# A time-mix and MLP kernel: G's rank product and mix beside decay's products, and steps in another order

## The chip, the cores and the metric

The kernel runs on the 8 cores of one Trainium2 chip, each on two of the sixteen sequences; nothing passes between cores. The time is the device time in microseconds of the slowest core. All arithmetic is in float32, apart from the first MLP product, which is made of three products of rounded parts.

## The reference

Per sequence of 512 tokens and 256 channels, both branches read the same normalised x (`xn`) and are added to x:

```python
xs = jnp.pad(x, ((0, 0), (1, 0), (0, 0)))[:, :-1]
xx = xs - x
xxx = x + xx * time_maa_x
m = jnp.tanh(xxx @ time_maa_w1).reshape(Bc, Tc, 5, TM_DIM)
m = jnp.einsum('btfe,fec->fbtc', m, time_maa_w2)      # mw, mk, mv, mr, mg
xg = x + xx * (time_maa_g + mg)                       # likewise xw, xk, xv, xr
r = xr @ W_r ; k = xk @ W_k ; v = xv @ W_v
g = jax.nn.silu(xg @ W_g)
w = time_decay + jnp.tanh(xw @ time_decay_w1) @ time_decay_w2
# per head: y_t = r_t (S + u k_t v_t);  S = S * exp(-exp(w_t)) + k_t v_t
return group_norm(y) * g @ W_o
# and the MLP: silu(layernorm(xn) @ dequant(fc1) + b1) @ dequant(fc2) + b2, half of it added
```

The rank product gives 5 x 32 columns; G's are the last 32. Decay's hidden width is 64.

## The kernel before

Channels lie on the partitions, tokens along the free dimension. A core's 1024 tokens are four units of 256 tokens. For each unit the steps are: normalise and turn x (`xn_turn`), subtract the shifted tokens (`shift`), the rank product with its tanh (`rank`), the five mixes (`mixes` for V, W, K, R by four 32-row parts of the array together, `mix_g` for G alone), their bias on ScalarE (`mix`), the scaling by xx on VectorE (`scale_mix`) and the addition of xn. That addition is VectorE's for units 0 and 1 (`add_early`) and a GpSimd DMA that adds in memory for units 2 and 3 (`add_xn`). Then come the projections (`project`), decay's two products (`decay_rank`, `decay_out`) with a tanh between, the pair levels and scores (`levels`, `scores`, `inside_first`, `inside_last`), the state contributions of blocks of 8 tokens (`rises`, `odd_rises`, `even_rises`), the scan over the blocks (`scan`), four products of state and receptance (`times_r`) and their sums on TensorE (`sum_y`). Last are the group norm (`group_var`, `inverse`, `deviation`, `group_rstd`), the gate and the output (`output_mlp` with 16 fc2 records, `output_mix`). The MLP's first product is `mlp_in` in four pieces a unit, its inputs are split by `split_z`.

Every engine runs its own list of steps, written out by hand at the end of its block. The stage loop `for s in range(1, UNITS - 1)` works on the projections of unit n = s + 1, the state of unit s and the output of unit q = s - 1. PSUM is a ring of seven banks; `tiles()` writes down in which order TensorE fills them, and TensorE waits for the reader of the tile seven back (`bank_free`). A tile's readers wait on the count of filled tiles. GpSimd's queue carries the first layer-norm arithmetic (`layer_norms`), which follows VectorE's `moments`, and then the additions. SP's queue loads x in three parts, the weights between them, and stores the output.

The rank product, the mix of G and decay's first product before:

```python
for name, cols in zip(RANKS, (slice(0, P), slice(P, MIX * TM))):
    fill(name, n, sum_of(half(0), [(w1_sb[:, c, cols], xxx[:, c]) for c in range(CT)]))
...
fill("mg", n, [p for a in range(CT) for p in sum_of(half(a), [
    (w2g_sb[:, a * P:(a + 1) * P], m_sb[0:TM, 1])])])
...
fill("td", n, sum_of(half(0), [(dw1_sb[:, c], mixed[W_][:, c]) for c in range(CT)]))
```

One float32 product stands in the profile as two records.

## Time and profile before

| | us |
|---|---|
| median of 3 runs | 206.8 (206.58 to 207.29) |
| profiled execution, its time | 205.77 |
| its longest span (core 7) | 204.0 |
| spans of the cores | 201.6 to 204.0 |
| busy on core 7: TensorE, VectorE, ScalarE, GpSimd | 181.5, 155.1, 115.4, 27.6 |

The span runs from the first to the last instruction of a core. The engines are PE (TensorE; PEld its weight loads), DVE (VectorE), ACT (ScalarE), POOL (GpSimd), SP (the queue of the DMAs). In a timeline each row gives the start, the length from the first start to the last end, the engine, the line, the tiles as out<-in, the count, and in brackets the idle time before with what ended it. Matmul records overlap, so their durations don't add up. An entry like 128*64 is the used part of the array, rows by columns.

### The profile page before, as it was taken

What the parts mean: (1) busy time and instruction counts of PE and PEld (TensorE: products, weight loads), DVE (VectorE), ACT (ScalarE), POOL (GpSimd) and SP (SyncE); (2) the same over time, 40 slices, a digit from 0 to 9 for tenths busy, and PEclk for the clock granted to TensorE, in tenths of its full rate; (3) what the DMA queues carried; (4) which work ended last, traced back from release to release, by engine and by line L of the source; (5) the groups of instructions that cost most, each with busy time, mean ns of one, the idle gap of its engine ahead of it and who ended that gap; (6) DMA issues with size and microseconds to landing.
All of it is one profiled execution on the core that took longest, in us unless ns stands there. A gap on an engine that the chain in (4) does not pass through costs nothing.

```text
span 204.0 us, 4056 instructions; the slowest of 8 cores (201.6 to 204.0 us)
## 1 busy us (share of the span) xinstructions
PE 181.5 (89%) x1610; PEld 134.5 (66%) x1610; DVE 155.1 (76%) x264; ACT 115.4 (57%) x233; POOL 27.6 (14%) x66
## 2 busy tenths in 40 slices
PE   7478699999799459999999998999999993999993
PEld 6342567577577136896677777967778792866872
DVE  3462999999999497999999397899862899941512
ACT  2345278899962807888770559679523779200100
POOL 3562830000000000560000005600000000000000
PEclk9997599999999966999999999699999998599999
DMA  4899800000000000294000102940000100000101
GB/s 126 198 305 289 282 6 2 2 0 3 0 3 0 0 3 0 33 162 68 0 2 3 51 2 32 161 71 0 0 3 11 40 3 0 3 0 0 56 0 51
DMA packets 8837, 10.05 MB, mean 49 GB/s; under 512 B 913, under 2 KB 8433, under 8 KB 8689
## 3 DMA queue, kind: packets, MB, share of 16 engines
q1 hardware_dynamic: 6098, 7.17, 11.9%
q0 software_dynamic: 2720, 2.62, 9.0%
q8 instruction: 13, 0.21, 0.4%
q14 instruction: 6, 0.05, 0.1%
HBM read 6.12 MB, written 1.05 MB: 35 GB/s over the span
## 4 chain that ended last, share of the span: by engine, by line
PE 39%; DVE 8%; ACT 7%; issue 2%; DVEq 0%
PE ring L648 15%; PE ring L461 8%; PE y_ps L619 4%; DVE z_buf L1294 4%; PE ring L654 4%; PE ring L550 2%; PE ring L591 2%; ACT vx L908 2%; ACT mixed L852 1%; DVE start L1284 1%; ACT y L967 1%; DVE fc_sb L1140 1%; PE ring L574 1%; PE ring L683 1%; ACT start L924 1%
## 5 line engine op out<-in xcount | busy, mean ns | idle before, releaser
L1294 DVE TENSOR_TENSOR z_buf<-start,rk 128x2048 f32<-128x2048 f32 x16 | 35.8, 2287 | 2.4 <-PE y_ps L619 2.3
L648 PE MATMUL ring<-fc_sb,y 128*128 128x256 f32 x128 | 31.9, 406 | 0.4 <-DVE fc_sb L1140 0.4
L648 PEld LDWEIGHTS ring<-fc_sb,y 128*128 128x128 f32 x128 | 25.8, 205 | 5.4 <-issue 1.6
L433 POOL DMA_DIRECT2D mixed<-xnT x10 | 12.5, 2157 | 90.8 <-DVE mixed L1171 90.8
L619 PE MATMUL y_ps<-z_buf,gather 128*32 128x256 f32 x256 | 18.3, 413 | 5.0 <-DVE z_buf L1294 5.0
L461 PE MATMUL ring<-hT_hi,fc_hi 128*128 128x256 f32 x64 | 19.6, 307 | 0.0
L461 PE MATMUL ring<-hT_lo,fc_hi 128*128 128x256 f32 x64 | 18.5, 290 | 0.0
L461 PE MATMUL ring<-hT_hi,fc_lo 128*128 128x256 f32 x64 | 18.5, 289 | 0.0
L967 ACT ACTIVATE y<-ring,vec 128x256 f32<-128x256 f32 x32 | 13.4, 490 | 7.5 <-PE ring L461 7.5
L852 ACT ACTIVATE mixed<-ring,vec 128x256 f32<-128x256 f32 x40 | 15.5, 504 | 1.6 <-PE ring L502 0.9
L619 PEld LDWEIGHTS y_ps<-z_buf,gather 128*32 128x32 f32 x256 | 7.2, 115 | 13.4 <-DVE z_buf L1294 6.5
L1171 DVE TENSOR_TENSOR mixed<-mixed,xx 128x512 f32<-128x512 f32 x20 | 13.5, 685 | 1.3 <-ACT mixed L852 1.0
L461 PEld LDWEIGHTS ring<-hT_hi,fc_hi 128*128 128x128 f32 x64 | 12.7, 198 | 2.7 <-issue 1.9
L461 PEld LDWEIGHTS ring<-hT_lo,fc_hi 128*128 128x128 f32 x64 | 12.6, 198 | 0.0
L461 PEld LDWEIGHTS ring<-hT_hi,fc_lo 128*128 128x128 f32 x64 | 12.6, 197 | 0.0
L806 ACT ACTIVATE xn_tok<-x_sb,ln 128x256 f32<-128x256 f32 x8 | 4.4, 593 | 12.7 <-POOL ln L422 12.7
L461 PE MATMUL ring<-mixed,wv_sb 128*128 128x256 f32 x32 | 9.2, 438 | 2.4 <-DVE mixed L1176 2.4
L908 ACT ACTIVATE vx<-ring,here 128x512 f32<-128x512 f32 x16 | 9.8, 710 | 1.7 <-PE ring L574 1.7
L461 PEld LDWEIGHTS ring<-mixed,wv_sb 128*128 128x128 f32 x32 | 6.8, 224 | 5.1 <-DVE mixed L1176 3.9
L1284 DVE TENSOR_TENSOR_SCAN start<-grow,start 128x1056 f32<-128x1056 f32 x4 | 9.4, 2358 | 0.4
L1275 DVE SCALAR_TENSOR_TENSOR start<-ring,parity,start 128x128 f32<-128x128 f32 x32 | 8.6, 343 | 1.0 <-ACT start L924 0.9
L461 PE MATMUL ring<-mixed,wg_sb 128*128 128x256 f32 x32 | 7.9, 391 | 1.4 <-DVE start L1275 1.4
(148 smaller groups left out, 361.8 us busy)
## 6 DMA issues: line engine op xcount, KB each, us to landing
mixed<-xnT POOLq DMA_DIRECT2D x10, 256.0 KB, 6.4
y<-fc_q SPq DMA_DIRECT2D x1, 1024.0 KB, 8.6
fc_sb<-fc_q SPq DMA_DIRECT2D x1, 1024.0 KB, 11.0
sc<-fc_s SPq DMA_DIRECT2D x1, 1024.0 KB, 10.7
out<-resid SPq DMA_DIRECT2D x3, 256.0 KB, 2.2
x_sb<-x SPq DMA_DIRECT2D x2, 256.0 KB, 3.4
x_sb<-x SPq DMA_DIRECT2D x1, 512.0 KB, 11.0
wv_sb<-W_v SPq DMA_DIRECT2D x1, 256.0 KB, 5.1
```

The costliest lines, as they stand in the source:

```text
L433: nc.gpsimd.dma_start(mixed[f][:, :, :], xnT[:, :, tok(n, 1)], accum_op=ALU.add).then_inc(mix_added[f], 16)
L461: last = nc.tensor.matmul(ring[0:rows, AT[name, u] % RING, part], w, m, start=start, stop=stop)
L619: last = nc.tensor.matmul(y_ps[rows, g // 2], gather[:, k], z[:, i * 2 + lo, a], start=(k == 0), stop=(k == STRIPES - 1))
L648: nc.tensor.matmul(out, y1[q % 2][:, f, t * P:(t + 1) * P], fc2_sb[:, f], start=(f == 0), stop=False)
L654: last = nc.tensor.matmul(out, y_sb[q % 2][:, c, t * P:(t + 1) * P], wo_sb[:, c], start=False, stop=(c == CT - 1))
L852: last = activation(mixed[f][:, a], pair(TILE_OF[f], n)[:, a], ACT.Identity, bias=vec[:, k:k + 1])
L908: last = activation(vx[:, i].rearrange("p t c -> p (t c)"), bank("vt", u), ACT.Copy, scale=here[:, i:i + 1])
L967: last = activation(y1[u % 2][:, f + k], pair(f"fc{f}", u)[:, k], ACT.Silu, bias=vec[:, FC1B + f + k:FC1B + f + k + 1])
L1171: tt(m, m, xx[:, :, :], ALU.mult).then_inc(mix_scaled, 1)
L1275: last = nc.vector.scalar_tensor_tensor(s, own[:, :, t], parity[:, 0:1], s, ALU.mult, ALU.add)
L1284: nc.vector.tensor_tensor_scan(s, grow[:, :, :].rearrange("p l i -> p (l i)"), s, 0.0, ALU.mult, ALU.add).then_inc(scan_done, 1)
L1294: tt(z_of(u, g)[:, :, :, :], start[:, g * lanes:(g + 1) * lanes, 0:BLOCKS].unsqueeze(3).to_broadcast([P, lanes, BLOCKS, STEP]), rk[u % 2][ ...
```

## The change

1. G's rank product (128 rows, 32 columns) leaves `rank` and is issued in turn with decay's first product (128 rows, 64 columns), into partitions 64 to 95 of the same bank; one tanh over 96 partitions drains both. G's mix (32 rows) is issued in turn with decay's second product (64 rows), from rows 64 to 95. The tiles `w1g` and the early `mg` go.
2. G's bias, scaling and addition come later: the bias behind the decays, VectorE's scaling and addition behind the gate of unit q; the addition is VectorE's for all units, and GpSimd's DMAs are eight instead of ten. `xx` gets a second buffer for it.
3. G's projection stands behind `output(q, 0)`; the rises stand behind two more MLP pieces; in the last unit `output_mlp` stands ahead of `group_rstd`, and the third state product ahead of the group norm.
4. At the start, VectorE's third moments and ScalarE's normalisations of units 1 and 2 come later; the fc1 scales are spread in two parts. `split_z(1)` comes behind the last state products of unit 0.

```diff
-RANKS = ["w1", "w1g"]
-MIXES = ["mv", "mw", "mk", "mr", "mg"]
+MIXES = ["mv", "mw", "mk", "mr"]
...
-        xx = sb("xx", [P, CT, TU])
+        xx = [sb(f"xx{a}", [P, CT, TU]) for a in range(2)]
...
-        m_sb = sb("m_sb", [P, 2, TU])
-        tdh = sb("tdh", [TD, TU])
+        m_sb = sb("m_sb", [P, TU])
+        tdh = sb("tdh", [TD + TM, TU])
...
             for n in range(2, UNITS):
-                for f in MIX_ORDER:
+                for f in MIX_ORDER[:-1]:
                     add_xn(n, f)
...
             def decay_rank(n):
...
-                fill("td", n, sum_of(half(0), [(dw1_sb[:, c], mixed[W_][:, c]) for c in range(CT)]))
+                bank_free(pe, AT["td", n])
+                to = bank("td", n)[:, half(0)]
+                for c in range(CT):
+                    nc.tensor.matmul(to[0:TD], dw1_sb[:, c], mixed[W_][:, c], start=(c == 0), stop=(c == CT - 1))
+                    last = nc.tensor.matmul(to[TD:TD + TM], w1_sb[:, c, P:MIX * TM], xxx[:, c],
+                                            start=(c == 0), stop=(c == CT - 1))
+                last.then_inc(tile_filled, 1)
 
             def decay_out(n):
                 drained(pe, "td", n)
-                fill("dw", n, [p for a in range(CT) for p in sum_of(half(a), [(dw2_sb[:, half_w(a)], tdh[:])])])
+                bank_free(pe, AT["dw", n])
+                bank_free(pe, AT["mg", n])
+                for a in range(CT):
+                    decay = nc.tensor.matmul(bank("dw", n)[:, half(a)], dw2_sb[:, half_w(a)], tdh[0:TD],
+                                             start=True, stop=True)
+                    if a == CT - 1:
+                        decay.then_inc(tile_filled, 1)
+                    last = nc.tensor.matmul(bank("mg", n)[:, half(a)], w2g_sb[TD:TD + TM, half_w(a)], tdh[TD:TD + TM],
+                                            start=True, stop=True)
+                last.then_inc(tile_filled, 1)
...
             rank(0)
-            xn_turn(1)
             mixes(0)
-            spread_scales()
+            spread_scales(0, 2)
             project(0, V_, "v")
             decay_rank(0)
-            mix_g(0)
+            xn_turn(1)
+            spread_scales(2, 4)
...
-            project(1, G_, "g")
-            rank(2)
             mlp_in(0, 0)
             mlp_in(0, 2)
+            project(1, G_, "g")
             sum_y(0, 0)
             mlp_in(0, 4)
             sum_y(0, 1)
             mlp_in(0, 6)
+            rank(2)
...
                 mixes(n)
                 mlp_in(s, 0)
-                mix_g(n)
                 group_var(q)
-                rises(s)
                 mlp_in(s, 2)
                 mlp_in(s, 4)
+                rises(s)
...
                 sum_y(s, 2)
+                output(q, 0)
                 project(n, G_, "g")
-                output(q, 0)
                 sum_y(s, 3)
...
             mlp_in(u, 6)
+            output_mlp(u - 1, 0)
             group_rstd(u - 1)
-            output_mlp(u - 1, 0)
...
             xn(0)
-            normalise(1)
             act.wait_ge(rank_loaded, RANK_LOADS * 16)
             rank(0)
-            xn(1)
             for f in MIX_ORDER[:-1]:
                 mix(0, f)
-            normalise(2)
+            normalise(1)
             values(0)
             decay_rank(0)
-            mix(0, G_)
+            xn(1)
             drained(act, SCALES[-1], 0)
...
             keys(0)
             decays(0)
+            mix(0, G_)
             receptances(0)
-
+            normalise(2)
             rank(1)
...
                 for f in MIX_ORDER[:-1]:
                     scale_mix(n, f)
                 inverse(q)
-                scale_mix(n, G_)
                 even_rises(s)
                 scan(s)
                 for g in range(GROUPS):
                     times_r(s, g)
                 group_norm(q)
                 gate(q)
+                scale_mix(n, G_)
+                add_early(n, G_)
...
             times_r(u, 1)
+            times_r(u, 2)
             group_norm(q)
             gate(q)
-            times_r(u, 2)
```

Three places of the order in which the instructions stand.

VectorE at the start, behind the centring of W_v. BN_STATS and BN_AGGR are the moments, `mixed` the mixes, `y_1` the place of the fc1 weights. Before:

```order
L1108 TENSOR_TENSOR wv_sb<-wv_sb,wv_sum 128x128 x4
L1085 BN_STATS x_stats<-x_sb 128x6 x4
L1089 BN_AGGR x_mom<-x_stats 128x2 x4
L1171 TENSOR_TENSOR mixed<-mixed,xx 128x512
L1176 TENSOR_TENSOR mixed<-mixed,xnT 128x512
```

and now, from the fc1 scaling on:

```order
L1142 SCALAR_TENSOR_TENSOR y_1<-y_1,ring 128x512 x4
L1127 TENSOR_TENSOR xx<-xnT 128x512
L1178 SCALAR_TENSOR_TENSOR xxx<-xx,vec,xnT 128x256 x2
L1185 TENSOR_TENSOR mixed<-mixed,xx 128x512
L1190 TENSOR_TENSOR mixed<-mixed,xnT 128x512
L1098 BN_STATS x_stats<-x_sb 128x6 x4
L1102 BN_AGGR x_mom<-x_stats 128x2 x4
L1149 TENSOR_TENSOR fc_lo<-y_1,fc_hi 128x2048
```

The third moments moved from ahead of unit 0's first mix to behind its last, G's, and unit 1's shift and rank input stand ahead of G's pair.

TensorE in stage s = 1, from V's projection to the gate's first output (`tdh` is the tanh of decay's and now also G's first product). Before:

```order
L461 MATMUL ring<-mixed,wv_sb 128x256 x4
L461 MATMUL ring<-mixed,dw_sb 64x256 x2
L619 MATMUL y_ps<-z_buf,gather 32x256 x8
L461 MATMUL ring<-mixed,wk_sb 128x256 x4
L641 MATMUL ring<-ident,rstd_wide 128x128 x2
L461 MATMUL ring<-tdh,dw_sb 128x256 x2
L619 MATMUL y_ps<-z_buf,gather 32x256 x8
L461 MATMUL ring<-mixed,wr_sb 128x256 x4
L619 MATMUL y_ps<-z_buf,gather 32x256 x8
L461 MATMUL ring<-mixed,wg_sb 128x256 x4
L648 MATMUL ring<-fc_sb,y_0 128x256 x8
```

and now, from decay's first product on:

```order
L516 MATMUL ring<-mixed,dw_sb 64x256
L517 MATMUL ring<-xxx,w_sb 32x256
L516 MATMUL ring<-mixed,dw_sb 64x256
L517 MATMUL ring<-xxx,w_sb 32x256
L633 MATMUL y_ps<-z_buf,gather 32x256 x8
L463 MATMUL ring<-mixed,wk_sb 128x256 x4
L655 MATMUL ring<-ident,rstd_wide 128x128 x2
L527 MATMUL ring<-tdh,dw_sb 128x256
L531 MATMUL ring<-tdh,w2g_sb 128x256
L527 MATMUL ring<-tdh,dw_sb 128x256
L531 MATMUL ring<-tdh,w2g_sb 128x256
L633 MATMUL y_ps<-z_buf,gather 32x256 x8
```

Decay's and G's products stand in turn; G's projection (`wg_sb`) has left this stretch and stands behind the first output.

TensorE in the last unit, behind its last MLP piece. Before:

```order
L641 MATMUL ring<-ident,rstd_wide 128x128 x2
L648 MATMUL ring<-fc_sb,y_0 128x256 x8
L619 MATMUL y_ps<-z_buf,gather 32x256 x16
L654 MATMUL ring<-wo_sb,y_sb 128x256 x2
L648 MATMUL ring<-fc_sb,y_0 128x256 x8
```

and now:

```order
L662 MATMUL ring<-fc_sb,y_0 128x256 x8
L655 MATMUL ring<-ident,rstd_wide 128x128 x2
L633 MATMUL y_ps<-z_buf,gather 32x256 x16
L668 MATMUL ring<-wo_sb,y_sb 128x256 x2
L662 MATMUL ring<-fc_sb,y_0 128x256 x8
```

The eight fc2 products and the two turned deviations have changed places.

## Rows read from the trace of the kernel before

**Rows 1.** The page: its head, and the clock in 40 slices.
```profile
span 204.0 us, 4056 instructions; the slowest of 8 cores (201.6 to 204.0 us)
...
PEclk9997599999999966999999999699999998599999
```

**Rows 2.** TensorE's timeline (start, length, line, tiles, count, idle before): waits.
```profile
73.45 1.93 PE L619 MATMUL y_ps<-z_buf,gather 128*32 128x256 f32 x16 [4.95 <-DVE z_buf L1294]
...
172.96 0.69 PE L641 MATMUL ring<-ident,rstd_wide 128*128 128x128 f32 x2 [3.52 <-ACT rstd_wide L949]
...
173.45 6.17 PE L648 MATMUL ring<-fc_sb,y 128*128 128x256 f32 x16
```

**Rows 3.** Groups by form, TensorE: out<-in, count | busy us, mean ns.
```profile
L461 PE MATMUL ring<-m_sb,w2g_sb 32*128 32x256 f32 x16 | 4.4, 394 | 0.0
...
L461 PE MATMUL ring<-mixed,dw_sb 128*64 128x256 f32 x16 | 4.3, 392 | 0.0
...
L461 PE MATMUL ring<-xxx,w_sb 128*32 128x256 f32 x16 | 4.2, 385 | 0.0
```

**Rows 4.** TensorE's timeline: MLP pieces, decay's first products, sums, projection.
```profile
57.58 0.39 PE L461 MATMUL ring<-hT_hi,fc_hi 128*128 128x256 f32 x1
...
60.64 1.07 PE L619 MATMUL y_ps<-z_buf,gather 128*32 128x256 f32 x16
...
93.05 1.08 PE L461 MATMUL ring<-mixed,dw_sb 128*64 128x256 f32 x4
...
94.06 1.07 PE L619 MATMUL y_ps<-z_buf,gather 128*32 128x256 f32 x16
...
102.21 1.99 PE L461 MATMUL ring<-mixed,wg_sb 128*128 128x256 f32 x8
```

**Rows 5.** VectorE's timeline: the start, up to the levels of unit 0.
```profile
18.85 1.41 DVE L1085 BATCH_NORM_STATS2 x_stats<-x_sb 128x6 f32<-128x256 f32 x4 [5.40 <-DMA x_sb<-x]
...
28.46 0.69 DVE L1171 TENSOR_TENSOR mixed<-mixed,xx 128x512 f32<-128x512 f32 x1
...
33.56 0.65 DVE L1186 TENSOR_TENSOR e<-e,rk 128x512 f32<-128x512 f32 x1
```

**Rows 6.** ScalarE's timeline: unit 1's normalisation, the rounding of fc1.
```profile
12.66 1.09 ACT L806 ACTIVATE xn_tok<-x_sb,ln 128x256 f32<-128x256 f32 x2 [4.08 <-POOL ln L422]
...
28.41 1.91 ACT L996 ACTIVATE fc_hi<-y 128x2048 fp32r<-128x2048 f32 x1
```

**Rows 7.** VectorE's timeline: from the split of z to fc2, last unit's rises.
```profile
70.51 0.69 DVE L1121 TENSOR_TENSOR hT_lo<-hT,hT_hi 128x512 fp32r<-128x512 f32 x1 [2.55 <-ACT hT_hi L837]
...
75.74 0.68 DVE L1228 TENSOR_TENSOR y_sb<-ring,v_sb 128x512 f32<-128x512 f32 x1
...
86.91 2.16 DVE L1275 SCALAR_TENSOR_TENSOR start<-ring,parity,start 128x128 f32<-128x128 f32 x8 [0.42 <-ACT start L924]
...
91.55 8.90 DVE L1294 TENSOR_TENSOR z_buf<-start,rk 128x2048 f32<-128x2048 f32 x4
...
100.36 0.86 DVE L1333 SCALAR_TENSOR_TENSOR y_sb<-y_sb,vec,ring 128x256 f32<-128x256 f32 x2
...
102.10 2.25 DVE L1140 SCALAR_TENSOR_TENSOR fc_sb<-fc_sb,sc 128x2048 f32<-128x2048 int32 x1
...
165.38 2.16 DVE L1275 SCALAR_TENSOR_TENSOR start<-ring,parity,start 128x128 f32<-128x128 f32 x8
```

**Rows 8.** The page's DMA issues: the additions that GpSimd issues.
```profile
mixed<-xnT POOLq DMA_DIRECT2D x10, 256.0 KB, 6.4
```

**Rows 9.** TensorE's timeline: outputs of stage 1, keys, rises and sums of stage 2.
```profile
104.61 3.69 PE L648 MATMUL ring<-fc_sb,y 128*128 128x256 f32 x16 [0.41 <-DVE fc_sb L1140]
...
118.99 0.66 PE L561 MATMUL ring<-ident,rk 128*128 128x128 f32 x4
...
126.07 2.12 PE L591 MATMUL ring<-vx,kt_sb 32*32 32x128 f32 x128 [0.77 <-ACT mixed L852]
...
136.54 1.07 PE L619 MATMUL y_ps<-z_buf,gather 128*32 128x256 f32 x16
```

More of the change, by code:

```diff
@@ L246, in time_mix_and_mlp @@
         mix_ready = sem("mix_ready")
-        mix_added = [sem(f"mix_added{f}") for f in range(MIX)]
+        g_mixed = sem("g_mixed")
+        mix_added = [sem(f"mix_added{f}") for f in range(MIX - 1)]
         decay_ready = sem("decay_ready")
@@ L323, in mixed_up @@
         def mixed_up(eng, n, f):
-            if n < 2:
-                eng.wait_ge(mix_ready, n * COUNT + order(f))
+            if f == G_:
+                eng.wait_ge(g_mixed, n + 1)
+            elif n < 2:
+                eng.wait_ge(mix_ready, n * (COUNT - 1) + order(f))
             else:
@@ L490, in rank @@
                 pe.wait_ge(xxx_ready, n + 1)
-                for name, cols in zip(RANKS, (slice(0, P), slice(P, MIX * TM))):
-                    fill(name, n, sum_of(half(0), [(w1_sb[:, c, cols], xxx[:, c]) for c in range(CT)]))
+                fill("w1", n, sum_of(half(0), [(w1_sb[:, c, 0:P], xxx[:, c]) for c in range(CT)]))
             def mixes(n):
@@ L502, in mixes @@
                         last = nc.tensor.matmul(bank(TILE_OF[f], n)[:, half(a)], w2_sb[rank_rows, a * P:(a + 1) * P],
-                                                m_sb[rank_rows, 0], start=True, stop=True)
+                                                m_sb[rank_rows], start=True, stop=True)
                         if a == CT - 1:
                             last.then_inc(tile_filled, 1)
-            def mix_g(n):
-                drained(pe, "w1g", n)
-                fill("mg", n, [p for a in range(CT) for p in sum_of(half(a), [
-                    (w2g_sb[:, a * P:(a + 1) * P], m_sb[0:TM, 1])])])
             def decay_rank(n):
@@ L531, in project, with spread_scales @@
                     (w[:, c, half_w(a)], mixed[f][:, c]) for c in range(CT)])])
-            def spread_scales():
+            def spread_scales(first, last):
                 pe.wait_ge(scales_loaded, 16)
                 pe.wait_ge(consts_ready, 1)
-                for k, name in enumerate(SCALES):
+                for k in range(first, last):
+                    name = SCALES[k]
                     fill(name, 0, [(slice(0, BANK), ones_row[:], sc1_row[:, k * BANK:(k + 1) * BANK], True, True)])
@@ L841, in rank @@
             def rank(n):
+                filled("w1", n)
                 if n > 0:
-                    act.wait_ge(tile_filled, after("mg", n - 1))
-                for k, rows in enumerate((P, TM)):
-                    filled(RANKS[k], n)
-                    activation(m_sb[0:rows, k], pair(RANKS[k], n)[0:rows, 0], ACT.Tanh).then_inc(act_drained, 1)
+                    act.wait_ge(tile_filled, after(MIXES[-1], n - 1))
+                activation(m_sb[:], bank("w1", n)[:, 0:TU], ACT.Tanh).then_inc(act_drained, 1)
             def mix(n, f):
@@ L1016, in _ @@
             decays(1)
+            mix(1, G_)
             receptances(1)
+            second_norm(1)
+            mlp_silu(0, 0)
+            mlp_silu(0, 2)
             gates(1)
-            second_norm(1)
+            mlp_silu(0, 4)
+            mlp_silu(0, 6)
             rank(2)
-            for f in range(0, FT, 2):
-                mlp_silu(0, f)
             normalise(3)
@@ L1036, in _ @@
                 mlp_silu(s, 0)
-                mix(n, G_)
                 odd_rises(s)
@@ L1049, in _ @@
                 decays(n)
+                mix(n, G_)
                 receptances(n)
-                gates(n)
                 if n + 2 < UNITS:
@@ L1121, in split_z, with scale_fc1 @@
                 tt(hT_lo[:, :, :], hT[:, :, :], hT_hi[:, :, :].bitcast(F32), ALU.subtract).then_inc(z_split, 1)
-            def scale_fc1():
+            def scale_fc1(first, last):
                 dve.wait_ge(fc1_loaded, 16)
-                for k, name in enumerate(SCALES):
+                for k in range(first, last):
+                    name = SCALES[k]
                     dve.wait_ge(tile_filled, after(name, 0))
@@ L1375, in _ @@
             centre_wv()
-            moments(2)
             for f in MIX_ORDER[:-1]:
@@ L1379, in _ @@
                 add_early(0, f)
-            scale_fc1()
+            scale_fc1(0, 2)
+            scale_fc1(2, 4)
+            shift(1)
+            mix_rank(1)
             scale_mix(0, G_)
             add_early(0, G_)
-            shift(1)
-            mix_rank(1)
+            moments(2)
             split_fc1()
@@ L1392, in _ @@
             inside_first(0)
-            for f in MIX_ORDER[2:]:
+            for f in MIX_ORDER[2:-1]:
                 scale_mix(1, f)
```

46 lines of the change are left out of this document (24 added, 22 removed).

## The prediction

> **What bounds the kernel now.** I read the page's slices first, then the waits of TensorE in its timeline, the groups by form, and the timelines of VectorE and ScalarE. All figures are of core 7, the slowest, with a span of 204.0 us [rows 1]. The profiled execution took 205.77, 1.8 above its span, and the median of the runs is 206.8, 1.0 above that: a span worked out here becomes a median by adding 2.8. A measurement of this kernel tells about 0.3% from no change, that is 206.2 to 207.4.
>
> The clock row has a digit for each 5.1 us. After the start it falls below 9 three times: 66 from 71 us, 6 from 127 us, 85 from 168 us [rows 1]. TensorE has two long waits, 4.95 us for VectorE's state product before 73.45 and 3.52 us for ScalarE's deviations before 172.96, and the work behind both is slow: 16 gather records take 1.93 us instead of 1.07, 16 output records 6.17 [rows 2, 4]. Elsewhere TensorE hardly waits. But VectorE is as full over long stretches, so time taken off TensorE counts only where VectorE doesn't come last. That is the question of this change.
>
> **The two small products.** G's rank product is busy 4.2 us in all, G's mix 4.4: some 1.05 and 1.1 us for each of four units, with nothing beside them [rows 3]. They now stand in turn with decay's, in columns 64 to 95 beside 0 to 63, or rows 64 to 95 beside 0 to 63. Parts of equal size overlap: 16 gather records of four column groups take 1.07 us, where four decay records alone take 1.08 [rows 4]. No row has a 64-wide part beside a 32-wide one. Ends: with full overlap a pair costs decay's own time, 4.3/4 = 1.08 [rows 3]. With none, four products of 0.43, each with a change of form of 0.15, cost 2.3. (From 93.05 to 94.06 are 1.01 us for four records [rows 4]; a record advances by 256 columns twice over at 2.4 GHz, 0.215, so 0.86, and 0.15 is left for the change.) I take the full overlap: the split columns of the gather records are nearest. It takes 2.1 us a unit from TensorE.
> Against it speaks the Trainium skill, TensorEngine Tiling (Array Packing), Key Properties: changing the tiling mode, not just the tile, drains TensorE. By that the sum would come out 1.25 us longer, as the second rival does; the 0.15 at a change of form agrees with a cost of that kind.
>
> **How little of it is on the path, stage by stage.**
>
> *Start.* VectorE waits 5.40 us, until 18.85, for the third part of x, as that part's moments stand ahead of the first mix [rows 5]. They now stand behind. ScalarE's first rank tanh no longer stands behind unit 1's normalisation, which waited 4.08 us [rows 6]. Unit 0's mixing starts at about 13.8, some 7 us earlier. This doesn't last, because G's bias now stands on ScalarE behind the rounding of fc1 (1.91 us, [rows 6]), keys and decays. Estimate: four mix pairs on VectorE (a scaling and an addition, 0.69 each [rows 5], 1.34 as a pair) end at 19.2; four pieces of fc1 scaled, 21.6; rounding, 23.5; keys and decays, 1.4 each, 26.3; bias, 27.1. VectorE had been free since 23.2. It now adds G's pair (28.4), the moments (1.8), the split of fc1 (2.3) and begins the levels at 32.4; before 33.56 [rows 5]. Gained: 1.15. Bounds: nothing, if the bias is a microsecond late; 5, if VectorE never waits for it. I take 1.15, as it is the only value built from durations. TensorE waits twice here, for G's pair, and for unit 1's rank tanh, which stands behind the normalisation of unit 2, whose scales come from the late moments. I cost both at nothing: VectorE's unbroken work until 68 covers them.
>
> *Unit 1's levels and state.* VectorE waited 2.55 us for ScalarE's transposed norm before the split of z, with two state products behind it [rows 7]. The split now stands behind these, and the wait is gone. A wait of 0.2 for G's bias of unit 1 comes in. So unit 1's inside products start at 72.2 instead of 75.74 [rows 7]: 3.5 gained (0.95 + 2.55).
>
> *Stage 1, to fc2.* The rises stand behind two more MLP pieces; 24 MLP products take 3.06 us, 57.58 to 60.64 [rows 4]. TensorE: unit 0's last sum until 72.8, mixes 73.9, an MLP piece 75.4, a wait for the squares 76.4, variance 77.3, two pieces 80.3. VectorE can take the first rise 2.35 us after TensorE begins them: 82.7, before 86.91 [rows 7]. From there it works without a break: even rises and scan 4.64 (86.91 to 91.55), four state products 8.9, norm and gate 1.75 (100.36 to 102.10), G's pair 1.34, fc2's scaling 2.25. Ends at 101.55; before 104.35 [rows 7]. The pair is new in this place; G's addition was one of ten transfers of GpSimd's, each 6.4 us to landing [rows 8], and VectorE's scaling stood in the shadow of the rises. V's transfer, begun near 78.6, lands near 85, as TensorE arrives.
> TensorE gets its first state product at 82.7 + 4.64 + 2.23 = 89.55. Behind that it has 8.15 us of work: K and R 1.93 each (1.99 busy, [rows 4]), deviations 0.2, decay 1.08, three sums of 1.0. At 97.7 it needs the scaled fc2: a wait of **3.85 us** where there was one of 0.41 [rows 9]. From there to the turning of the next keys were 14.4 us, 104.61 to 118.99 [rows 9]; G's rank product leaves (1.0), G's projection comes in (1.93): 15.35. The keys are turned at 116.9. Gained so far: 2.1.
>
> *Stage 2.* Before, unit 2's first sum stood 17.55 us behind the keys, 118.99 to 136.54 [rows 9]. Now the rises begin 8.0 behind them (keys and values 1.5, mixes 1.1, three MLP pieces 4.5, variance 0.9), and 2.35, 4.64 and 2.23 follow: 17.2. TensorE is through at 14.3, so it waits 3 us. Thus G's mix and the old wait of 0.77 [rows 9] are merely exchanged for a wait. Afterwards the same work stands in another order, and G's pair (1.34) hides behind 3.69 us of output products [rows 9]. Gained: 0.2, in all 2.3.
>
> *Last unit.* Its first 16 output records move ahead of the deviations, into the wait of 3.52, and so run warm: 3.69 instead of 6.17. That would be 6.0. But they still can't be gated sooner. VectorE takes the rises at 165.38 - 2.3 = 163.1 [rows 7]; 4.64, three state products (6.7) and 1.75 for norm and gate make 176.2. TensorE is through with its MLP at 172.96 - 3.52 - 2.3 = 167.1, then output products 3.6, deviations 0.4, two sums 2.0: 173.1. A new wait of about 3. Gained: 3.0.
>
> Sum: 2.1 + 0.2 + 3.0 = 5.3, a span of 198.7, if the clock never falls anew. But behind the 3.85 us before fc2 I expect a fall, since the wait of 3.52 had one; its price is 6.17 - 3.69 = 2.5. A span of 201.2, a median of 204.0; rounded up for what else is cold, **204.1**.
>
> **The rivals.**
> 1. *The clock holds before fc2's products.* For it: after the 0.77 wait the rises took 2.12 us, hardly slower. Against: both long waits had falls. 204.1 - 2.5 = 201.6. Chance 0.15.
> 2. *The pairs don't overlap.* In units 0 to 2 most of it goes into the new waits; the second pair of unit 3 is on the path: 2.3 - 1.08 = 1.25, so 205.4. If a change comes at each of eight records, 8 x 0.365 = 2.9, it is 206. For it: each change of form costs 0.15. Against: nothing that shows different parts of the array in each other's way. Chance 0.17, of which 0.10 faster, 0.04 same, 0.03 slower.
> 3. *Slower: the clock falls at the other new waits too*, that before the first sum of stage 2 (3 us) and that before the last unit's first gated output (3 us), each at up to 2.5. One fall makes 206.6, no change (chance 0.12); two make 208.7 with a little in VectorE's shadow (0.18). It decides at the second. For it: 3 is near 3.52. Against: at 127 a stretch of narrow products (mix, variance, rises) had a fall [rows 1, 9], and the rises between MLP pieces may avoid it.
> 4. *As forecast*: 0.38.
>
> Faster 0.38 + 0.15 + 0.10 = 0.63; same 0.12 + 0.04 = 0.16; slower 0.18 + 0.03 = 0.21. The range goes from a held clock and half a microsecond more at the start, 201.0, to two further falls, 208.6. What lies outside is a start that gains up to 5, or three further falls.
>
> **What would show it.** Right: V's first projection near 15 us; a wait of 3 to 4 us for fc2's scaling near 98; waits for z_buf of 2 to 3 us before the first sum of units 1 and 2; the deviation wait gone, one of 3 us for y_sb in the last unit instead; decay's and G's records in pairs a few ns apart. Wrong: such records 0.2 or 0.3 us apart; no wait at fc2, so that VectorE was no bound there and more than 5 us are gained; the levels of unit 0 beginning behind 33.5; four or more falls of the clock.

## The result, and the profile after

The changed kernel takes 213.27 us (median of 4 runs, 212.39 to 214.84) where the kernel before takes 206.79: ratio 1.032, 95% interval 1.024 to 1.040. It is slower by 6.5 us; forecast were 2.7 less, and the time lies above the range. The profiled execution took 213.29, 1.8 above its span. In some executions of the kernels below, the cores of a die show a lower granted clock and end later: such executions stay out of the ratios (all of e6's do), and cores with a mean clock below 0.9 out of the spans. The page, as in [rows 1]:

```profile
span 211.5 us, 4049 instructions; the slowest of 8 cores (207.4 to 211.5 us)
...
PEclk9796889679999999978999999999999999988999
```

TensorE's waits on core 5 (line that waits, tile, releaser: us in total, times, longest). The prediction put the first at nothing and has nothing of the second. It has the waits for `y_sb` and for `fc_sb`. It also has waits for `z_buf`, but before the first sums of units 1 and 2, where none came: the 2.0 us here stand at 76.97, before a later sum of unit 0.

```profile
PE ring L503 <- ACT m_sb L857: 6.0, 2, 5.4
PE ring L463 <- ACT y L978: 4.4, 2, 2.6
PE ring L668 <- DVE y_sb L1355: 2.8, 1, 2.8
...
PE y_ps L633 <- DVE z_buf L1308: 2.1, 2, 2.0
PE ring L662 <- DVE fc_sb L1154: 1.6, 1, 1.6
```

**The pairs.** TensorE's timeline, core 5, unit 2's two pairs (start, length, tiles, count):

```profile
98.04 0.65 PE L516 MATMUL ring<-mixed,dw_sb 128*64 128x256 f32 x2
98.61 0.62 PE L517 MATMUL ring<-xxx,w_sb 128*32 128x256 f32 x2
99.16 0.65 PE L516 MATMUL ring<-mixed,dw_sb 128*64 128x256 f32 x2
99.74 0.40 PE L517 MATMUL ring<-xxx,w_sb 128*32 128x256 f32 x1
99.74 0.42 PE L633 MATMUL y_ps<-z_buf,gather 128*32 128x256 f32 x3
...
101.15 1.99 PE L463 MATMUL ring<-mixed,wk_sb 128*128 128x256 f32 x8
...
103.29 0.70 PE L527 MATMUL ring<-tdh,dw_sb 64*128 64x256 f32 x2
103.92 0.69 PE L531 MATMUL ring<-tdh,w2g_sb 32*128 32x256 f32 x2
104.54 0.70 PE L527 MATMUL ring<-tdh,dw_sb 64*128 64x256 f32 x2
105.17 0.69 PE L531 MATMUL ring<-tdh,w2g_sb 32*128 32x256 f32 x2
105.79 1.07 PE L633 MATMUL y_ps<-z_buf,gather 128*32 128x256 f32 x16
```

Decay's products (64 wide) and G's (32 wide) stand one behind the other. A product is two records; the second pair's four products start 0.62 or 0.63 apart, and the pair takes 105.79 - 103.29 = 2.50. The first pair takes 101.15 - 98.04 - 1.00 = 2.1, with 1.00 for the 16 gather records. Each of the four products is a change of form. So a unit's pairs cost 4.6 us, more than the 4.3 that the four products cost when they stood apart (twice 1.08 and the two of G, [rows 3]). At 99.74 something does overlap: three gather records, 32 wide, start together with the last product of G, also 32 wide.

**The start.** VectorE, then ScalarE, then GpSimd, then TensorE, core 5, around the levels of unit 0:

```profile
24.12 1.48 DVE L1142 SCALAR_TENSOR_TENSOR y<-y,ring 128x512 f32<-128x512 int32 x2 [2.27 <-PE ring L463]
...
32.61 0.69 DVE L1185 TENSOR_TENSOR mixed<-mixed,xx 128x512 f32<-128x512 f32 x1 [5.49 <-ACT mixed L863]
...
35.68 2.26 DVE L1149 TENSOR_TENSOR fc_lo<-y,fc_hi 128x2048 fp32r<-128x2048 f32 x1
37.89 0.66 DVE L1200 TENSOR_TENSOR e<-e,rk 128x512 f32<-128x512 f32 x1
```
```profile
22.41 0.38 ACT L868 ACTIVATE tdh<-ring 96x256 f32<-96x256 f32 x1 [2.67 <-PE ring L517]
...
31.76 0.82 ACT L863 ACTIVATE mixed<-ring,vec 128x256 f32<-128x256 f32 x2
...
40.11 1.09 ACT L818 ACTIVATE xn_tok<-x_sb,ln 128x256 f32<-128x256 f32 x2 [6.61 <-POOL ln L424]
41.11 0.36 ACT L857 ACTIVATE m_sb<-ring 128x256 f32<-128x256 f32 x1
```
```profile
35.84 2.15 POOL L421 TENSOR_TENSOR ln<-x_mom,minus_one 128x4 f32<-128x4 f32 x1 [15.01 <-DVE x_mom L1102]
...
39.83 0.24 POOL L424 TENSOR_TENSOR ln<-ln 128x4 f32<-128x4 f32 x1
```
```profile
41.52 2.09 PE L503 MATMUL ring<-m_sb,w_sb 32*128 32x256 f32 x16 [5.45 <-ACT m_sb L857]
```

The levels of unit 0 begin at 37.89; the estimate was 32.4, and before it was 33.56 on core 7 [rows 5] and 34.9 on cores 2 and 5. VectorE stands 5.49 us for G's bias of unit 0, which ScalarE reaches at 31.76. And as VectorE takes the third moments only behind G's pair, the part of GpSimd's chain that gives ScalarE its scales ends at 40.07; ScalarE waits 6.61 us for it, and unit 1's rank tanh (`m_sb`), queued behind, releases TensorE's mixes at 41.52 after a wait of 5.45. They run slow, 2.09 us instead of the 1.15 of unit 2's mixes (81.49); the granted clock from 41.5 to 44.6 is 0.50.

**Stage 1.** TensorE, then VectorE, core 5:

```profile
88.15 1.90 PE L605 MATMUL ring<-vx,kt_sb 32*32 32x128 f32 x128
...
93.28 0.58 PE L463 MATMUL ring<-hT_hi,fc_hi 128*128 128x256 f32 x1 [2.65 <-ACT y L978]
...
111.42 0.89 PE L662 MATMUL ring<-fc_sb,y 128*128 128x256 f32 x3 [1.64 <-DVE fc_sb L1154]
```
```profile
90.49 2.16 DVE L1289 SCALAR_TENSOR_TENSOR start<-ring,parity,start 128x128 f32<-128x128 f32 x8 [2.11 <-ACT start L935]
...
107.54 0.69 DVE L1185 TENSOR_TENSOR mixed<-mixed,xx 128x512 f32<-128x512 f32 x1 [1.80 <-ACT mixed L863]
...
108.91 2.25 DVE L1154 SCALAR_TENSOR_TENSOR fc_sb<-fc_sb,sc 128x2048 f32<-128x2048 int32 x1
```

Behind the rises TensorE wants a bank of the ring for its fourth MLP piece. That bank is held by an earlier piece until ScalarE's silu (L978) has drained it, and the silu now stands behind ScalarE's copies of the rises. The wait of 2.65 us is followed by slow products, 93.28 to 96, 0.21 us apart instead of 0.12, at a granted clock of 0.50.

**The last unit**, TensorE, core 5:

```profile
178.04 3.62 PE L662 MATMUL ring<-fc_sb,y 128*128 128x256 f32 x16
...
187.23 1.13 PE L668 MATMUL ring<-wo_sb,y_sb 128*128 128x256 f32 x4 [2.83 <-DVE y_sb L1355]
188.19 5.30 PE L662 MATMUL ring<-fc_sb,y 128*128 128x256 f32 x16
```

The output products run warm and the wait for the deviations is gone, as forecast; a wait of 2.83 stands before the first gated output, and on 5 of 8 cores the next 16 records of fc2 take 5.30 instead of 3.62 (granted clock on core 5: 0.68).

### The profile page after: what moved, and what is told of

Same layout as the page of the kernel before. It is cut to its first block, busy times and chain, and to the rows that moved or that the text cites. A ratio compares the mean times of both kernels' runs of the same rounds, so it can differ in the third digit from the quotient of the medians.

```text
span 211.5 us, 4049 instructions; the slowest of 8 cores (207.4 to 211.5 us)
## 1 busy us (share of the span) xinstructions
PE 184.8 (87%) x1610; PEld 133.1 (63%) x1610; DVE 156.3 (74%) x266; ACT 114.6 (54%) x229; POOL 31.3 (15%) x64
## 4 chain that ended last, share of the span: by engine, by line
PE 66%; DVE 14%; ACT 10%; issue 4%; POOL 3%; DMA 2%; DVEq 0%; ACTq 0%; POOLq 0%
PE ring L463 20%; PE ring L662 13%; DVE z_buf L1308 5%; PE y_ps L633 4%; PE ring L668 4%; PE ring L605 3%; PE ring L564 3%; PE ring L503 3%; PE ring L516 2%; PE ring L527 2%; PE ring L517 2%; PE ring L479 2%; ACT y L978 2%; ACT start L935 2%; PE ring L531 2%
## 5 line engine op out<-in xcount | busy, mean ns | idle before, releaser
L662 PE MATMUL ring<-fc_sb,y 128*128 128x256 f32 x128 | 31.1, 399 | 1.6 <-DVE fc_sb L1154 1.6
L662 PEld LDWEIGHTS ring<-fc_sb,y 128*128 128x128 f32 x128 | 25.0, 199 | 6.8 <-issue 2.1
L435 POOL DMA_DIRECT2D mixed<-xnT x8 | 10.0, 1985 | 81.8 <-DVE mixed L1185 81.8
L463 PE MATMUL ring<-hT_hi,fc_hi 128*128 128x256 f32 x64 | 19.7, 308 | 2.6 <-ACT y L978 2.6
L1185 DVE TENSOR_TENSOR mixed<-mixed,xx 128x512 f32<-128x512 f32 x20 | 13.6, 692 | 10.3 <-ACT mixed L863 10.2
L633 PE MATMUL y_ps<-z_buf,gather 128*32 128x256 f32 x256 | 17.3, 385 | 2.1 <-DVE z_buf L1308 2.1
L463 PE MATMUL ring<-hT_lo,fc_hi 128*128 128x256 f32 x64 | 18.6, 291 | 0.0
L463 PE MATMUL ring<-hT_hi,fc_lo 128*128 128x256 f32 x64 | 18.6, 290 | 0.0
L863 ACT ACTIVATE mixed<-ring,vec 128x256 f32<-128x256 f32 x40 | 15.4, 490 | 1.5 <-PE ring L503 1.5
L978 ACT ACTIVATE y<-ring,vec 128x256 f32<-128x256 f32 x32 | 13.1, 497 | 5.6 <-PE ring L463 5.5
L463 PEld LDWEIGHTS ring<-hT_hi,fc_hi 128*128 128x128 f32 x64 | 12.6, 197 | 4.8 <-ACT y L978 3.3
L463 PEld LDWEIGHTS ring<-hT_lo,fc_hi 128*128 128x128 f32 x64 | 12.6, 197 | 0.0
L463 PEld LDWEIGHTS ring<-hT_hi,fc_lo 128*128 128x128 f32 x64 | 12.6, 197 | 0.0
L503 PE MATMUL ring<-m_sb,w_sb 32*128 32x256 f32 x64 | 5.5, 467 | 7.0 <-ACT m_sb L857 6.0
L668 PE MATMUL ring<-wo_sb,y_sb 128*128 128x256 f32 x32 | 8.4, 389 | 3.4 <-DVE y_sb L1355 2.8
L463 PE MATMUL ring<-mixed,wv_sb 128*128 128x256 f32 x32 | 8.5, 410 | 2.4 <-ACT y L978 1.7
```

Of the source, the lines that this page charges most:

```text
L435: nc.gpsimd.dma_start(mixed[f][:, :, :], xnT[:, :, tok(n, 1)], accum_op=ALU.add).then_inc(mix_added[f], 16)
L463: last = nc.tensor.matmul(ring[0:rows, AT[name, u] % RING, part], w, m, start=start, stop=stop)
L503: last = nc.tensor.matmul(bank(TILE_OF[f], n)[:, half(a)], w2_sb[rank_rows, a * P:(a + 1) * P], m_sb[rank_rows], start=True, stop=True)
L633: last = nc.tensor.matmul(y_ps[rows, g // 2], gather[:, k], z[:, i * 2 + lo, a], start=(k == 0), stop=(k == STRIPES - 1))
L662: nc.tensor.matmul(out, y1[q % 2][:, f, t * P:(t + 1) * P], fc2_sb[:, f], start=(f == 0), stop=False)
L668: last = nc.tensor.matmul(out, y_sb[q % 2][:, c, t * P:(t + 1) * P], wo_sb[:, c], start=False, stop=(c == CT - 1))
```

## The experiments

In what follows "span" is the median of a kernel's core spans in its profiled execution: 202.9 before, 209.9 after. A stage's mark is likewise a median over the cores of that execution. The last column has the median over the cores of all executions. e1 to e3, e5, e10 and e11 each edit the kernel after the change. Timelines are of core 5 unless another is named.

| | edit | ratio to before (95%) | span | span, all executions |
|---|---|---|---|---|
| before | | 1 | 202.9 | 202.6 to 202.9 |
| after | | 1.032 (1.024 to 1.040) | 209.9 | 209.1 |
| e1 | G's parts padded to decay's size | 1.020 (1.013 to 1.027) | 207.0 | 206.1 |
| e5 | G's products behind decay's, 32 wide | 1.020 (1.010 to 1.030) | 208.8 | 207.9 |
| e2 | moments and normalisation earlier | 1.017 (1.009 to 1.025) | 206.9 | 206.7 |
| e3 | rises ahead of the two MLP pieces | 1.022 (1.016 to 1.028) | 207.8 | 207.9 |
| e11 | fc2 scaled ahead of G's pair | 1.032 (1.026 to 1.037) | 208.4 | 208.6 |
| e10 | last unit's gate ahead of the third product | 1.021 (1.016 to 1.026) | 206.0 | 206.4 |
| e6 | e1 + e2 + e3 | none | 201.2 | 202.0 |
| e7 | e6 + e11's edit | 0.983 (0.976 to 0.989) | 199.2 | 198.8 |
| e8 | e7 + e10's edit | 0.962 (0.958 to 0.966) | 194.9 | 195.4 |
| e12 | e8, G's products behind decay's, both 64 | 0.961 (0.957 to 0.966) | 195.5 | 195.4 |
| e9 | e8, G's parts 32 again | 0.977 (0.971 to 0.983) | 198.4 | 197.6 |
| e4 | before + the last unit's swap alone | 0.982 (0.977 to 0.987) | 198.8 | 199.0 |

The median span of one kernel moves from execution to execution, by up to 2.5 us in e2 (205.6 to 208.2). So the difference of two single profiled executions is good to a microsecond at best. The ratios of e1, e2, e5 and e7 rest on two executions each.

**e1, equal parts.** G's weights get 32 columns, or 32 rows, of zeros, so that its parts are 64 like decay's.

```diff
-                    last = nc.tensor.matmul(to[TD:TD + TM], w1_sb[:, c, P:MIX * TM], xxx[:, c],
+                    last = nc.tensor.matmul(to[TD:P], w1_sb[:, c, P:P + TD], xxx[:, c],
...
-                    last = nc.tensor.matmul(bank("mg", n)[:, half(a)], w2g_sb[TD:TD + TM, half_w(a)], tdh[TD:TD + TM],
+                    last = nc.tensor.matmul(bank("mg", n)[:, half(a)], w2g_sb[TD:P, half_w(a)], tdh[TD:P],
```

> The change, with G's parts widened by zeros to the size of decay's: 64 columns (64 to 127) in the rank product, 64 rows in the mix. Same number of products. Theory A, it is the change between parts of unequal size that keeps the products of a pair apart (pairs of 2.24 and 2.50 us in the changed kernel): with equal sizes the two products of a pair start some 10 ns apart, the pairs take 1.0 to 1.15 us each, and of the 2.6 us a unit that TensorE gets back 1 to 1.4 in unit 2 and as much in unit 3 are on the path: 2 to 4 us faster than the change (209 to 211). Theory B, alternating products with tiles of different names or banks never overlap: pairs stay above 2 us and the time stays at 213.

TensorE's timeline of e1, the first pair and the first records of the second:

```profile
136.94 0.43 PE L517 MATMUL ring<-mixed,dw_sb 128*64 128x256 f32 x1
136.95 0.43 PE L518 MATMUL ring<-xxx,w_sb 128*64 128x256 f32 x1
...
142.27 0.48 PE L528 MATMUL ring<-tdh,dw_sb 64*128 64x256 f32 x1
142.27 0.48 PE L532 MATMUL ring<-tdh,w2g_sb 64*128 64x256 f32 x1
...
143.33 0.42 PE L634 MATMUL y_ps<-z_buf,gather 128*32 128x256 f32 x4
```

The records start within 0.01 us of each other, and the second pair takes 143.33 - 142.27 = 1.06 instead of 2.50. Unequal size was what kept them apart. In the whole span 2.9 us are gained (3.0 over all executions), far less than 1.4 for each of eight pairs, because TensorE now reaches its waits sooner. Its wait for fc2 in stage 1 is 2.25 to 3.65 us instead of 1.64, and on 7 of 8 cores the 16 records behind it take 5.38 or 6.7 us instead of 3.69. The waits of the start (5.4), the ring and the gate are still there. TensorE in e1, core 1:

```profile
107.54 6.71 PE L663 MATMUL ring<-fc_sb,y 128*128 128x256 f32 x16 [3.63 <-DVE fc_sb L1155]
```

**e5, fewer changes of form.** The same unequal parts, decay's two products first, then G's two.

```diff
                 for c in range(CT):
                     nc.tensor.matmul(to[0:TD], dw1_sb[:, c], mixed[W_][:, c], start=(c == 0), stop=(c == CT - 1))
+                for c in range(CT):
                     last = nc.tensor.matmul(to[TD:TD + TM], w1_sb[:, c, P:MIX * TM], xxx[:, c],
...
+                for a in range(CT):
                     last = nc.tensor.matmul(bank("mg", n)[:, half(a)], w2g_sb[TD:TD + TM, half_w(a)], tdh[TD:TD + TM],
```

> The change, with both products of decay first and then both of G's in each of the two pairs, not in turn: the number of changes of form in each pair falls from four to two. Theory A, nothing overlaps and each change of form costs 0.09 to 0.2 us: the pairs fall from 2.24 and 2.50 to about 1.95 and 2.1; some 0.7 us a unit less, at most 1.5 us in all (211.8 to 213.3). Theory B, products in turn do overlap in part: the pairs get longer or stay.

```profile
146.95 1.13 PE L528 MATMUL ring<-tdh,dw_sb 64*128 64x256 f32 x4
148.01 1.12 PE L533 MATMUL ring<-tdh,w2g_sb 32*128 32x256 f32 x4
149.06 1.07 PE L635 MATMUL y_ps<-z_buf,gather 128*32 128x256 f32 x16
```

This is unit 3's second pair: 149.06 - 146.95 = 2.11 instead of 2.50. Two changes fewer save 0.39 here, 0.2 each. The first pair of that unit takes 2.19 us in both kernels, so there nothing is saved, where 1.95 was expected. The span falls by 1.1 (1.2 over all executions) and e1's by 2.9 (3.0); the ratios of the two are the same, so that e1's larger gain needs the overlap rests on the spans and on e9 below.

**e2, the start.** VectorE's third moments between the halves of fc1's scaling, ScalarE's normalisation of unit 2 right behind the rounding of fc1.

```diff
+            normalise(2)
             keys(0)
...
             receptances(0)
-            normalise(2)
...
             scale_fc1(0, 2)
+            moments(2)
             scale_fc1(2, 4)
...
             add_early(0, G_)
-            moments(2)
```

> The change, with the third part's moments between the two halves of the fc1 scaling on VectorE, and ScalarE's normalisation of unit 2 right behind the rounding of fc1. Theory A, the wait of 5.4 us before unit 1's mixes comes from unit 2's late normalisation scales (GpSimd's arithmetic behind the late moments, 4.2 us): the wait falls under 1 us, unit 1's mixes come near 36 instead of 39.8 to 41.5; VectorE is the bound until unit 1's inside products, so only 1 to 2.5 us reach the end (211 to 212.3). Theory B, the whole 5.4 us reach the end: 208. Theory C: G's late bias is what binds VectorE, and the time doesn't move.

The wait of 5.45 for `m_sb` is gone. The mixes of unit 1 begin at 34.3 instead of 40.3, those of unit 2 at 76.1 instead of 80.5, and the span falls by 3.0 (2.4 over all executions), where 1 to 2.5 were expected. Part of it is GpSimd's (GpSimd, then VectorE):

```profile
22.56 0.20 POOL L421 TENSOR_TENSOR ln<-x_mom,minus_one 128x4 f32<-128x4 f32 x1 [2.83 <-DVE x_mom L1102]
...
24.07 0.20 POOL L424 TENSOR_TENSOR ln<-ln 128x4 f32<-128x4 f32 x1
...
24.50 0.71 POOL L426 TENSOR_TENSOR ln<-ln 128x4 f32<-128x4 f32 x1
```
```profile
23.07 1.48 DVE L1142 SCALAR_TENSOR_TENSOR y<-y,ring 128x512 f32<-128x512 int32 x2 [0.59 <-PE ring L463]
24.46 0.69 DVE L1127 TENSOR_TENSOR xx<-xnT 128x512 f32<-128x512 f32 x1
```

The first step (L421) takes 0.20 us here, while VectorE waits, and 2.15 in the changed kernel, where it started at 35.84 and ended at 37.99, just behind VectorE's split of fc1 (35.68 to 37.94). Both inputs of the split lie in SBUF. L424 takes 0.20 beside VectorE's scaling, which has one input in PSUM (`ring`); L426 takes 0.71 and ends at 25.21, just behind VectorE's subtraction (24.46 to 25.15), which has both in SBUF. The Trainium skill, SBUF — State Buffer, "SBUF: two separate sides", has this: between a VectorE operation with two SBUF inputs and a GpSimd operation that reads SBUF, whichever starts first holds the port pair that they share as an exclusive lock, and the other waits for its end. The trace agrees.

VectorE's wait for G's bias at the start, 5.49 us in the changed kernel, stays: 4.77 in e2 and 4.76 in e8. No run moves that bias, so what it costs at the end is open.

**e3, the ring.** The rises back ahead of MLP pieces 2 and 3.

```diff
                 group_var(q)
+                rises(s)
                 mlp_in(s, 2)
                 mlp_in(s, 4)
-                rises(s)
```

> The change, with the rises again ahead of the second and third MLP pieces, as before the change. Theory A, the rises behind two MLP pieces make VectorE's state products late and put a new bank wait into TensorE (the fourth MLP piece waits for ScalarE's silu of the second, which stands behind the odd rises; 2.6 and 1.7 us): the two waits go, the state products of stages 1 and 2 come 2 to 3 us earlier, 2.5 to 5 us faster than the change (208.5 to 211). Theory B, TensorE's work between is the bound in any case: under 1 us.

The waits `ring L463 <- ACT y L978` are gone. The rises themselves wait in their place, for banks that ScalarE's mixes hold (`ring L605 <- ACT mixed L863`: 2.4 us in 2). The turning of stage 2's keys comes at 122.2 instead of 125.7, the end 2.1 earlier (1.2 over all executions), less than the 2.5 to 5 expected.

**e10 and e11, one step each.** e10 puts the norm and the gate of the last unit ahead of the third state product; e11 scales fc2 ahead of G's pair.

```diff
             times_r(u, 1)
-            times_r(u, 2)
             group_norm(q)
             gate(q)
+            times_r(u, 2)
```

> The change with one step put back: in the last unit the norm and the gate come ahead of the third state product again. Theory (the wait of 2.8 us before the last products, and the fall of the clock behind it, come from that product standing ahead of the gate): the wait for y_sb goes to under 1 us, the last unit is 3 to 4 us shorter, 209 to 210.5, ratio 1.010 to 1.020. Rival (TensorE then waits as long for the third state product): the same time as the change, ratio 1.03.

The wait for y_sb is 0.6 us. From the turning of the last keys to TensorE's last product it is 37.1 us instead of 41.0, with the 16 records of fc2 warm on all cores, and the ratio falls from 1.032 to 1.021. The theory holds; the time, 210.7, is 0.2 above what it gave.

```diff
                 gate(q)
+                if s == 1:
+                    scale_fc2()
                 scale_mix(n, G_)
                 add_early(n, G_)
                 carry_over(s + 1)
-                if s == 1:
-                    scale_fc2()
```

> The change with one step moved: VectorE scales fc2 ahead of G's pair in stage 1. Theory (VectorE stands 1.8 us there for ScalarE's late bias of G, and then has the pair to do, while TensorE waits for fc2): fc2 is scaled 3 us sooner, TensorE's wait of 1.6 us for it goes or shrinks, the keys of stage 2 are turned 1.5 to 3 us sooner and half of this lasts to the end: 210.5 to 212.5, ratio 1.018 to 1.028. Rival (TensorE's own work, with the drained pairs and G's projection, is the bound of stage 1, not VectorE): out of fc2's wait comes another, ratio 1.03, the same time as the change.

The wait for fc2 went, and the keys were turned 2.2 us sooner (123.5), as the theory has it. In the span 1.5 of it are left, but over all executions 0.5; the ratio is that of the change, outside the 1.018 to 1.028 expected. Whether anything is gained at the end stays open.

**e6, e7, e8, the steps together.**

> The change with three repairs together: equal parts (zeros), the third moments and unit 2's normalisation early, the rises ahead of MLP pieces 2 and 3. Theory A, the three causes add up: from the stage lengths of the single runs unit 2's mixes at 76 us, stage 1 about 41.5 (45.2 in the change), stage 2 39.8 (41.2), the rest 39 + 4.7: a span of 201 to 202, 203 to 205.5, faster than before by 1 to 3. Theory B, each repair only uncovers the same VectorE wait, and the sum is no better than the best single one, 209.5.

> e6_all, with VectorE's scaling of fc2 ahead of G's scaling and addition in stage 1. Theory A, in stage 1 TensorE's wait before the output products is for fc2, which stands on VectorE behind G's pair (1.4 us) and the wait for G's late bias (1.8): the output products start 1.5 to 3 us earlier and the end comes 1.5 to 3 us sooner than e6_all's. Theory B, TensorE then waits for G's projection instead and the gain is under 0.5.

> e7_fc2, with the last unit's group norm and gate on VectorE ahead of the third state product again. Theory A, TensorE's wait of 2.8 us before the last unit's first gated output is for a gate that stands 2.24 us too late: the wait falls to about 0.6, no state product comes too late, and the clock doesn't fall there: 2 to 4 us sooner than e7_fc2. Theory B: the sums then wait for the third state product, and it is 0 to 0.5.

e6's four counted cores have 200.2 to 202.7 us. Their median is 8.7 under the change (7.0 over all executions), where its three parts alone took off 2.9, 3.0 and 2.1 (3.0, 2.4 and 1.2). With the start, pairs and ring mended, TensorE's wait for fc2 is near what the prediction said (3.62 against 3.85), and a fall of the clock comes behind it. The 16 records take 5.30 to 5.38 us on three of these cores and 6.30 on one, 1.6 to 2.6 more than warm, where the prediction charged 2.5. TensorE in e6, core 0, stage 1:

```profile
100.80 5.30 PE L663 MATMUL ring<-fc_sb,y 128*128 128x256 f32 x16 [3.62 <-DVE fc_sb L1155]
```

The granted clock of this stretch is 0.69. The change itself never shows this, because its start and pairs were late; e1, with the pairs mended, does. e7's wait is 2.3 on 7 of 8 cores, and the span falls by 2.0 (3.2 over all executions). e8 takes the wait before the gate away as well. TensorE in e8, stage 1 and the last unit:

```profile
101.89 3.69 PE L663 MATMUL ring<-fc_sb,y 128*128 128x256 f32 x16 [2.29 <-DVE fc_sb L1155]
...
173.67 1.13 PE L669 MATMUL ring<-wo_sb,y_sb 128*128 128x256 f32 x4 [0.63 <-DVE y_sb L1356]
```

The median of e8's runs is 198.5 us, 3.8% faster than before. Its five edits alone sum to 2.9 + 3.0 + 2.1 + 1.5 + 3.9 = 13.4 us of span; together they bring 15.0. Over all executions it is 9.8 and 13.7: together they bring more than alone, as the waits that one edit leaves take up what another gains (in e1 the wait for fc2).

**e9 and e12, what the pairs are worth in e8.**

> The kernel of e8 with one thing undone: G's parts have their 32 columns and 32 rows again, as in the change. Theory (a 32-wide part never runs beside a 64-wide one, and VectorE now waits for nobody at fc2, so that TensorE's time counts): the records of a pair come one after another again, 2.2 to 2.5 us a pair where the equal parts took about 1.0; eight pairs' worth is 1.2 to 1.4 us for each of eight pairs, of which what lies ahead of a wait for VectorE is hidden; the pair in unit 3 and the start are not. 1.5 to 4 us slower than e8, ratio to the kernel before 0.970 to 0.982. Rival (the new waits take it all, as the prediction had it for units 0 to 2): within 1 us of e8, ratio 0.960 to 0.966. Second rival (unequal parts cost less in this order since they are issued behind other work): pairs under 1.5 us.

> The kernel of e8 with G's four products issued behind decay's four instead of in turn with them, parts of equal size still. Theory (only products that stand next to each other on different parts overlap): at the seam one record of each runs side by side and the rest alone, a pair takes 1.7 to 1.9 us instead of 1.0; 0.8 us for each of eight pairs, a gain of in-turn issue of 1 to 3 us in the whole, ratio to the kernel before 0.966 to 0.976. Rival (what counts is that VectorE and ScalarE come to the same point): within 0.5 us of e8, as decay_out is then whole earlier and ScalarE's exponents begin sooner.

e9: with unequal parts the span is 3.5 us longer (2.2 over all executions), 2.5 of it in stage 2 between V's projection and the first output products, where both of unit 3's pairs are on the path. The keys of stage 2 are turned only 1.0 later, and the wait for fc2 is gone on all cores (2.3 on most of e8's): up to there the pairs fill a wait, as the prediction had it for units 0 to 2. The first rival, by which such waits take it all, is out. e12: TensorE's timeline, where G's four records are issued behind decay's four:

```profile
89.98 0.43 PE L517 MATMUL ring<-mixed,dw_sb 128*64 128x256 f32 x1
89.99 0.43 PE L519 MATMUL ring<-xxx,w_sb 128*64 128x256 f32 x1
90.25 0.38 PE L517 MATMUL ring<-mixed,dw_sb 128*64 128x256 f32 x1
90.26 0.38 PE L519 MATMUL ring<-xxx,w_sb 128*64 128x256 f32 x1
```

They overlap as fully as in turn, and the time is e8's. The theory that only neighbours in the queue overlap fell: here the issue in turn brings nothing, the equal size everything.

**e4, the other way round.** The kernel before, with only the first output products of the last unit ahead of the deviations.

```diff
             mlp_in(u, 6)
+            output_mlp(u - 1, 0)
             group_rstd(u - 1)
-            output_mlp(u - 1, 0)
```

> The kernel before with one part of the change alone: in the last unit the 16 fc2 records of the first output stand ahead of the turned deviations. Theory A (the prediction's): the wait of 3.52 us for the deviations goes, the records run warm, and VectorE's gate, which here still comes ahead of the third state product, lets the output be closed soon: 2 to 4 us faster than before. Theory B: the gate takes it all back, and nothing moves.

From the turning of the last keys to TensorE's last product it is 37.1 us instead of 41.2, the span falls by 4.1, and the ratio is 0.982. This one line of the change was a gain from the start; the third state product ahead of the gate gave 3.9 of it back (e10), or 2.7 over all executions.

## Why the prediction was wrong

Taken between the kernel before (core 7) and after (core 5), the two profiled executions, against the marks of the prediction:

| mark | before | predicted | after | late |
|---|---|---|---|---|
| levels of unit 0 | 33.56 | 32.4 | 37.89 | 5.5 |
| VectorE's rises, stage 1 | 86.91 | 82.7 | 90.49 | 7.8 |
| fc2 scaled | 104.35 | 101.55 | 111.16 | 9.6 |
| stage 2's keys turned | 118.99 | 116.9 | 126.55 | 9.7 |
| unit 2's first sum | 136.54 | 134.2 | 143.88 | 9.7 |
| last unit's first outputs | 173.45 | 167.1 | 178.04 | 10.9 |
| first gated output, last unit | | 176.2 | 187.23 | 11.0 |
| span | 204.0 | 201.2 | 211.5 | 10.3 |

1. **"I take the full overlap: the split columns of the gather records are nearest."** Wrong. The gather records are of one size among themselves, and that is what the overlap hangs on (e1, e9, e12). The other end of that step, 2.3 a pair without overlap, was the right one: 2.1 and 2.50. The rule cited there, a drain at a change of the tiling mode (the Trainium skill, TensorEngine Tiling (Array Packing), Key Properties), agrees: starts 0.62 apart for products of two records, where 2 x 0.215 would do, and 0.2 a change in e5's second pair. It was the second rival, but its 205.4 to 206 missed as well: a drained pair also delays ScalarE's tanh behind it, at the start with a slow clock (19.03 to 22.31 for the first pair, 3.28 us).
2. **The start, "the only value built from durations".** The built value had the bias of G done at 27.1; it began at 31.76 and ended at 32.58. The first mix began at 15.11 instead of 13.8. The chain gave ScalarE's and VectorE's steps and left TensorE out. The first pair, the turning of unit 1 and the spreading of the last fc1 scales stood ahead of the fc1 scaling, which waited 2.27 for them, and K's projection ahead of the keys. That TensorE waits twice, "both at nothing", was wrong for the second: 5.45 us for `m_sb`. The prediction named this very wait and took VectorE's work to cover it. It gave no time to GpSimd's part of the moments' chain, 35.84 to 40.07. e2 shows that the place of the moments, with the normalisation that needs them, is worth 3.0 us at the end (2.4 over all executions).
3. **Stage 1, "two pieces 80.3" and the rises behind them.** A wait was missed: moving the rises behind two more MLP pieces puts the silus that free the ring's banks behind the rises on ScalarE. 4.4 us in two waits, one with slow products behind it. e3: 2.1 us at the end (1.2 over all executions).
4. **fc2.** The wait came, 1.64 instead of 3.85, because TensorE was late itself; VectorE had a wait of its own, 1.80 for G's bias, which stands behind the drained pair. The fall of the clock that the forecast charges 2.5 for did not come here. Three came elsewhere on core 5: behind the waits for `m_sb` (16 records in 2.09 instead of 1.15), for the ring (12 records, 1.1 more) and for `y_sb` (1.7 more). The third rival foresaw only the last of them; it had the direction, slower, but not the causes.
5. **Stage 2** was sized rightly: the rises 7.99 behind the keys (forecast 8.0), the first sum 17.33 behind them (17.2). A wait of 3 for z_buf was forecast there; it was 1.72 for the ring (139.79) and none for z_buf. VectorE's first state product of the stage was done at 143.76, as forecast 17.2 behind the keys; TensorE, which was to wait 3 us there, came at the same time, through its longer pair and the ring's wait.
6. **The last unit** had its waits right: the new one was 2.83 (forecast about 3), and the outputs ran warm. Its gain was not the 3.0 forecast, as a fall of the clock behind the new wait was left to the third rival. From the turning of the last keys to TensorE's last product it was 42.3 us before (core 7; 41.2 on the median core) and is 41.0 on the 5 cores with the fall, 39.3 on the others. The 1.3 us more between unit 2's first sum and these outputs is the second pair of unit 3, 2.50 where 1.08 was put. What the forecast overlooked is that its own swap and the later third product pull in opposite directions: e10 and e4.

The term that was mis-sized most is the one before the keys of stage 2: a gain of 2.1 became a loss of 7.6 (118.99 to 126.55). By the single undone steps it splits, in the end span, into pairs 2.9, moments and normalisation 3.0, ring 2.1 (3.0, 2.4 and 1.2 over all executions). e6 took off 8.7 for these 8.0 (7.0 for 6.6), so they about add up, as shares good to a microsecond. The wait for G's bias at the start has no share of its own, as no run removed it.

## What to carry over

Before two products are counted as running side by side, look for a pair of records of exactly those tile sizes; if the sizes differ, pad the smaller with zeros to the larger; here that cost no time, as the larger one set it. For each step that is moved later, follow also what it holds up on its engine: the silu that empties a ring bank, the small GpSimd chain behind the moments. Where a diff bundles many moves, each can be undone alone: here one line gave 1.8%, and the rest cost 5% (1.032 over 0.982).
